# A four-layer graph network on one core: where a block's edge sums are transposed, convolved and added to the nodes

**Trace summary.** How to read it: one execution, slowest core, us unless ns; L and a number is a source line. 1 busy time by engine, 2 the same in 40 slices (tenths; PEclk the granted TensorE clock), 3 DMA queues, 4 the chain that set the end, 5 groups by cost and what they waited for, 6 DMA issues and landing times. The chain is left out here.

```text
span 6074.4 us, 106768 instructions
## 1 busy us (share of the span) xinstructions
PE 4632.9 (76%) x21924; PEld 2783.7 (46%) x21925; DVE 3001.8 (49%) x7144; ACT 1650.5 (27%) x5170; POOL 3920.9 (65%) x3399
## 2 busy tenths in 40 slices
PE   3888888776666666666399997777878678888885
PEld 2444434435445554544277774333333344444443
DVE  4444444334444444444499995444444344444443
ACT  1333333321111111111022222333333223333331
POOL 0777777507888888888444432777777337777771
PEclk9888888886666666666577666888888879999997
DMA  4222222325656655655300001222222212222222
GB/s 123 77 78 77 78 76 78 81 84 91 87 86 87 88 86 87 87 85 86 72 0 0 0 0 34 75 76 74 76 75 74 72 49 76 75 76 76 74 76 71
DMA packets 438835, 428.64 MB, mean 71 GB/s; under 512 B 128216, under 2 KB 368008, under 8 KB 438680
## 3 DMA queue, kind: packets, MB, share of 16 engines
q0 software_dynamic: 233856, 266.94, 23.9%
q1 hardware_dynamic: 174310, 132.91, 7.9%
q10 hardware_dynamic: 30642, 28.52, 1.5%
HBM read 317.16 MB, written 110.87 MB: 70 GB/s over the span
## 5 line engine op out<-in xcount | busy, mean ns | idle before, releaser
L578 POOL DMA_INDIRECT gathered<-table,idx_slot x2448 | 2324.7, 950 | 1150.4 <-issue 1116.6
L560 POOL DMA_INDIRECT copy<-gathered,idx_slot x808 | 1308.0, 1619 | 451.2 <-ACT gathered L728 233.8
L747 ACT ACTIVATE ebuf<-ps,mask_k 128x96 f32<-128x96 f32 (+1 forms) x3030 | 750.0, 339 | 1114.7 <-PE ps L897 1104.5
L904 PE MATMUL ps<-ebuf 128*128 128x448 f32 (+1 forms) x1512 | 860.4, 655 | 111.8 <-ACT ebuf L747 72.0
L1345 DVE TENSOR_TENSOR ebuf<-ps,gathered 128x256 f32<-128x256 f32 x606 | 257.2, 425 | 1291.3 <-POOLq L576 1096.2
L886 PE MATMUL ps<-w,hidT 64*128 64x192 f32 (+1 forms) x4872 | 772.5, 380 | 4.4 <-ACT hidT L703 4.4
L886 PEld LDWEIGHTS ps<-w,hidT 64*128 64x128 f32 (+1 forms) x4872 | 579.0, 209 | 371.6 <-issue 331.0
L897 PE MATMUL ps<-ebuf 128*32 128x320 f32 x4848 | 468.7, 460 | 236.6 <-DVE ebuf L1355 236.1
L1350 DVE TENSOR_TENSOR ebuf<-ps,gathered 128x384 f32<-128x384 f32 x1212 | 612.5, 546 | 0.0
L926 PE MATMUL ps<-ebuf 128*120 128x128 f32 x1616 | 342.8, 379 | 335.7 <-DVE ebuf L1291 335.6
L878 PE MATMUL ps<-attr,w 128*128 128x256 f32 (+1 forms) x1224 | 548.5, 533 | 38.8 <-DMA attr<-in_a8T 14.5
(11 more groups left out here) (267 smaller groups left out, 5581.9 us busy)
## 6 DMA issues: line engine op xcount, KB each, us to landing
ebuf<-src_rows SPq DMA_DIRECT2D x202, 256.0 KB, 3.6
gathered<-table,idx_slot POOLq DMA_INDIRECT x2448
ebuf<-table SPq DMA_DIRECT2D x202, 75.0 KB, 2.1
copy<-gathered,idx_slot POOLq DMA_INDIRECT x808, 3.4
agg<-agg_stage ACTq DMA_DIRECT2D x50, 224.0 KB
agg_in<-agg SPq DMA_DIRECT2D x50, 224.0 KB, 2.7
table<-ebuf SPq DMA_DIRECT2D x25, 400.0 KB, 2.3
copy<-aggT ACTq DMA_DIRECT2D x8, 1040.0 KB
```

The costliest lines, as they stand in the source:

```text
L560: pool.indirect_dma_start(copies[j][:, :], bass.IndirectOffsetOnAxis(ap=idx_slot[:, s0:s0 + 1], axis=0), gathered[:, h, j, :], None, compu ...
L578: pool.indirect_dma_start(gathered[:, h, j, 0:D], None, table[l][:, :], bass.IndirectOffsetOnAxis(ap=idx_slot[:, h * BT + j:h * BT + j + 1 ...
L747: last = nc.scalar.activation(stage[:, a, c1:c1 + V * m].rearrange("p (m c) -> p m c", c=V), win_chunks[:, c0:c0 + step * (m - 1) + 1:step ...
L904: mm(ps_node[:, 0:wagg], s2[:, a, :], stage[:, a, 0:wagg], start=False, stop=False)\
```

**Old kernel.**

| | us |
|---|---|
| median of 3 runs | 6068.0 (6064.13 to 6073.07) |
| profiled execution | 6076.16, span 6074.4 |
| PE busy | 4632.9 (76%) |
| DVE busy | 3001.8 (49%) |
| ACT busy | 1650.5 (27%) |
| POOL busy | 3920.9 (65%) |
| gathers of layers 0, 2, 3 (L578, POOL) | 2448, mean 950 ns |
| scatters of layer 1 (L560, POOL) | 808, mean 1619 ns |

**Reference program.**

```python
w = relu(edge_length_embedded @ W_fc1) @ W_fc2        # per edge, 192 weights
y = linear(x)[edge_src]                               # gather of 160 features per edge
m = products of w, y and edge_attr                    # per edge
s = segment_sum(m, edge_dst)                          # 32 x 14 = 448 sums per node
x = layernorm(x + self_linear(x) * a + (s @ W_l2) * a)
```

**Modification.** The DRAM buffer, its stores and loads, and the two barriers behind the loop go in layers 0, 2 and 3. Instead, at the start of block b's iteration TensorE transposes block b-1's sums straight from `agg_stage` into the eighth PSUM bank and ScalarE evicts them; at its end TensorE convolves them into the window's bank and ScalarE evicts the result to `conv_all`. In layers 0 and 3 VectorE updates block b-2's nodes at the end of block b's iteration and takes their statistics at once; the self part is added to x already in `publish`. In layer 0 the edge count goes through the convolution as a 162nd column. The first block (on VectorE the first two, in layers 0 and 3) is peeled out of the loop.

```diff
-        agg_dram = {l: scratch(f"agg{l}", (NB * P, CNT_COL + 4)) for l in FC}
...
@@ scalar
+                    def transposed(b):
+                        act.wait_ge(nsem["aT_ps"], past + b + 1)
+                        act.wait_ge(nsem["conv_ps"], past + b + 1)
+                        nc.scalar.activation(aggT[:, 0, 0:384], banks[7][:, 0:384], ACT.Copy)
+                        rows = chunks[l][3]
+                        nc.scalar.activation(aggT[0:rows, 0, 384:512], banks[7][0:rows, 384:512], ACT.Copy)\
+                            .then_inc(nsem["aT"], 1)
+                    def convolved(b):
+                        act.wait_ge(nsem["conv_ps"], past + b + 2)
+                        nc.scalar.activation(conv_all[:, ds(b, 1), 0:CW], ps_win[:, 0:CW].unsqueeze(1), ACT.Copy)\
+                            .then_inc(nsem["conv"], 1)
+                    def block_edges(b, first):
...
+                        if first > 0:
+                            transposed(b - 1)
                         with act.Fori(0, np_) as p:
...
                         act.wait_ge(asem["agg_closed"], past + b + 1)
-                        act.wait_ge(asem["agg_stored"], b * 16 + (16 * past + 16))
                         nc.scalar.activation(agg_stage[:, 0:w], ps_node[:, 0:w], ACT.Copy)\
                             .then_inc(asem["agg_out"], 1)
-                        act.wait_ge(asem["agg_out"], past + b + 2)
-                        act.dma_start(agg_dram[l][ds(b * P, P), 0:w], agg_stage[:, 0:w])\
-                            .then_inc(asem["agg_stored"], 16)
+                        if first > 0:
+                            convolved(b - 1)
+                    blocks(act, 1, block_edges)
+                    transposed(NB - 1)
+                    convolved(NB - 1)
@@ tensor
+                def transposed(b):
+                    pe.wait_ge(nsem["aT"], past + b + 1)
+                    for c, rows in enumerate(chunks[l]):
+                        last = tr(banks[7][0:rows, P * c:P * c + P], agg_stage[:, P * c:P * c + rows], ident[:, :])
+                    last.then_inc(nsem["aT_ps"], 1)
+                def convolved(b):
+                    pe.wait_ge(nsem["aT"], past + b + 2)
+                    for c, rows in enumerate(chunks[l]):
+                        last = mm(ps_win[:, 0:CW], aggT[0:rows, 0, P * c:P * c + P], wconv[l][0:rows, c, :],
+                                  start=(c == 0), stop=(c == 3))
+                    last.then_inc(nsem["conv_ps"], 1)
...
                         pe.wait_ge(asem["agg_out"], past + b + 1)
                         mm(ps_node[:, 0:wagg], zeros_bf[:, 0:P], zeros_bf[:, 0:wagg], start=True, stop=False)
+                        if first > 0:
+                            transposed(b - 1)
...
                                     pe.wait_ge(q["hot_ready"], g + 1)
+                                    if a == 0 and first > 0:
+                                        pe.wait_ge(nsem["conv"], past + b)
                                     window(a)
...
+                        if first > 0:
+                            convolved(b - 1)
@@ vector
+                    def update(b):
+                        u0 = b * 5
+                        x, conv = x_all[:, ds(b, 1), :], conv_all[:, ds(b, 1), :]
+                        dve.wait_ge(nsem["conv"], past + b + 2)
+                        if l == 0:
...
+                            v.scalar_tensor_tensor(x, conv[:, :, 0:D], col(1), x, ALU.mult, ALU.add)\
+                                .then_inc(upd_own, 1)
+                            dve.wait_ge(upd_own, u0 + 5)
+                        else:
+                            v.scalar_tensor_tensor(x, conv[:, :, 0:D], av[:, ds(b, 1)], x, ALU.mult, ALU.add)\
+                                .then_inc(upd_own, 1)
+                            dve.wait_ge(upd_own, b + (NB * 5 + 1))
+                        v.bn_stats(stats[:, ds(b, 1), :], x).then_inc(stats_sem, 1)
...
+                        if l != 2 and first == 2:
+                            update(b - 2)
+                    blocks(dve, 0 if l == 2 else 2, block_edges)
+                    if l != 2:
+                        update(NB - 2)
+                        update(NB - 1)
```

More of the change, by code:

```diff
@@ L201, in gnn_kernel @@
         w2 = {l: sb(f"w2_{l}", [P, 2 * WW]) for l in FC}
-        wconv = {l: sb(f"wconv_{l}", [P, 4, 161]) for l in FC}
+        wconv = {l: sb(f"wconv_{l}", [P, 4, CW]) for l in FC}
         wnode = sb("wnode", [P, KW + 1, D])
@@ L302, in gnn_kernel @@
         sems = {}
-        asem = {n: sem(n) for n in ("agg_closed", "agg_out", "agg_stored", "node_ids", "pass_ids")}
+        asem = {n: sem(n) for n in ("agg_closed", "agg_out", "pass_ids")}
         for l in range(4):
@@ L315, in gnn_kernel @@
         nsem = {n: sem("n_" + n) for n in ("aT_ps", "aT", "conv_ps", "conv", "func_in", "func_out")}
-        nsem["in"] = [sem(f"n_in{k}") for k in range(U)]
         nsem["copies_in"] = [sem(f"n_copies_in{k}") for k in range(U)]
@@ L327, in gnn_kernel @@
         bil_own = sem("bil_own")
+        upd_own = sem("upd_own")
         def table_reg(eng, row, b, hi):
@@ L352, in gnn_kernel @@
                             (q["step_done"], 1), (q["fold_done"], 1)]
-        credits += [(asem["agg_out"], 1)]
-        credits += [(nsem[n], U) for n in ("aT", "conv", "conv_ps", "summed")]
+        credits += [(asem["agg_out"], 1), (nsem["conv"], 1), (nsem["aT"], 1), (nsem["conv_ps"], 1)]
+        credits += [(nsem["summed"], U)]
         credits += [(psem[n], U) for n in ("xT_ps", "xT", "out_ps", "row", "row2", "back")]
@@ L362, in pair_end @@
             return min(k // 2 * 2 + 2, U)
-        def conv_end(k):
-            return 3 if k < 3 else U
         MAXB = NB * (TA // BT)
@@ L376, in passes1, with blocks @@
             return eng.value_load(tab_p[0:1, 1:2], min_val=1, max_val=MAXG1)
-        chunks = [128, 128, 128, 64]
+        chunks = {l: (128, 128, 128, 65 if l == 0 else 64) for l in FC}
+        def blocks(eng, peel, body):
+            for b in range(peel):
+                body(b, b)
+            with eng.Fori(peel, NB) as b:
+                body(b, peel)
         @block.sync
@@ L478, in _ @@
                     sp.sem_inc(go, 1)
[L479 to L485, removed]
+                if l == 1:
+                    barrier(sp, "sp")
+                    with sp.Fori(0, NB // U) as u:
+                        for k in range(U):
                             sp.wait_ge(nsem["summed"], u * U + k + 1)
@@ L594, in _ @@
                         pool.sem_inc(q["landed"], 1)
-                barrier(pool, "pool")
-                barrier(pool, "pool")
                 if l == 1:
+                    barrier(pool, "pool")
+                    barrier(pool, "pool")
                     z = bsem
@@ L688, in body @@
                             nc.scalar.activation(row1[:, k, 3 * D:KW * D], y[:, 0:2 * D], ACT.Copy).then_inc(q["row2"], 1)
-                        if l > 0:
+                        if l in (1, 2):
                             nc.scalar.activation(x_all[:, ds(u * U + k, 1), :], xs[:, k:k + 1, :], ACT.Copy)\
@@ L711, in _ @@
                     hidden()
-                if l == 0:
-                    act.dma_start(agg_dram[l][0:P, 0:NB], av[:, :]).then_inc(asem["agg_stored"], 16)
                 if l == 1:
@@ L732, in _ @@
                     np_ = passes(act)
-                    with act.Fori(0, NB) as b:
+                    past = NB * (l - (l > 1))
+                    w = CNT_COL + 1 if l == 0 else CNT_COL
+                    def transposed(b):
[10 more added lines that the diff above has]
+                    def block_edges(b, first):
                         n = table_reg(act, 0, b, MAXB)
                         base = table_reg(act, 1, b, MAXB)
+                        if first > 0:
+                            transposed(b - 1)
                         with act.Fori(0, np_) as p:
@@ L755, in _ @@
                                     last.then_inc(q["stage_ready"], 1)
-                        past = NB * (l - (l > 1))
                         act.wait_ge(asem["agg_closed"], past + b + 1)
-                        act.wait_ge(asem["agg_stored"], b * 16 + (16 * past + 16))
-                        w = CNT_COL + 1 if l == 0 else CNT_COL
                         nc.scalar.activation(agg_stage[:, 0:w], ps_node[:, 0:w], ACT.Copy)\
                             .then_inc(asem["agg_out"], 1)
-                        act.wait_ge(asem["agg_out"], past + b + 2)
-                        act.dma_start(agg_dram[l][ds(b * P, P), 0:w], agg_stage[:, 0:w])\
-                            .then_inc(asem["agg_stored"], 16)
-                    act.wait_ge(asem["agg_stored"], 16 * (past + NB) + 16)
-                barrier(act, "act")
-                r = nsem
[L769 to L777, removed]
+                        if first > 0:
[3 more added lines that the diff above has]
+                    convolved(NB - 1)
+                r = nsem
```

(109 more changed lines are left out.)

**Outcome.** The kernel now needs 4.1% less time.

| | before | after |
|---|---|---|
| median, us | 6066.07 (4 runs) | 5817.25 (4 runs, 5812.76 to 5822.29) |
| ratio | | 0.9592, 95% interval 0.9577 to 0.9608 |
| profiled execution, us | 6076.16, span 6074.4 | 5822.29, span 5820.5 |
| PE busy, us | 4632.9 (x21924) | 4481.3 (x21924) |
| DVE busy, us | 3001.8 | 2978.3 |

A forecast was written before the change was run, and what follows sets the result against it. The prediction took GpSimd's gathers to bound the edge loops of layers 0, 2 and 3. Savings behind the loops of 88 + 88 + 64 = 240 us, with 2 us allowed at boundaries, led to 5830 us, range 5812 to 5870.

The forecast's parts named there:

- the loops keep their length: Edge loops of layers 0, 2, 3: a layer's 816 GpSimd gathers take about 1,025 us, which the change leaves as is.
- the convolution falls into the wait for the copy-out: At the 75 block boundaries: the moved convolution falls into the wait for the copy-out; no size of its own.
- 2 us in all for delays at the boundaries: Block boundaries in the loops: each longer by 1 to 2 us should be absorbed; 2 us allowed in all.
- 240 us go behind the loops: After the loops of layers 3, 0 and 2, where GpSimd has nothing to do: saved 88 + 88 + 64 = 240 us.
- one block's chain: What stays behind each loop, eviction to update: with exit leftovers 7.5 us in layer 3, 9 in layer 0, 6.5 in layer 2.
- the leftovers of the loop's exit: Behind the loops of layers 3, 0, 2: included in the 7.5, 9 and 6.5 us estimates, without a size of their own.
- the 5830 us forecast: Whole kernel: predicted time 5830 us, range 5812 to 5870; faster 0.96, same 0.01, slower 0.03.
- the 238 forecast: Whole kernel: net saving, from 240 us saved behind the loops and 2 us allowed for the boundaries.
- The strongest way to the other side: Boundaries not absorbed: 72 delays of 3.5 us bring back 252 us, time 6080 us; no separate chance, slower 0.03.

**Why the time fell by 249 us, and where the forecast was off.**

The main cause: the transposing, convolving, updating and taking of statistics of 24 of 25 blocks left three stretches in which GpSimd, which sets the time of the loops, stood idle, and went into those loops. The three stretches fell from 262.7 us to 15.6 us, by 247.0 us, while the gathers of these layers spanned 3071.4 us instead of 3066.7. Of the 262.7 us, 51.4 were the update and statistics of layers 0 and 3; some 17 of these, their self part, did not go into a loop but into an operation that was there already, in the publication of the table ahead of each of the two layers. The rest of the 262.7 us were the copy-out, reload, barriers, transposes, convolutions and their evictions.

Point by point:

- That the loops keep their length was right. The gathers still come every 1.26 us (238 in 300 us, before 239). This holds beyond what the change put there: with the transposes done twelve times over, 4.8 us more TensorE at each of 72 boundaries, the gathers span 3079.7 us, 5.6 us more than in the old order on the same chip, and the whole kernel took 5847.1 us in its one run, where a full charge would have made it 346 us (72 x 4.8) longer.
- That the convolution falls into the wait for the copy-out was right in part: in the boundary of layer 3 shown it ended 1.4 us after the copy-out. The forecast allowed 2 us in all for delays at the boundaries. The gathers spanned 4.7 us more, but not by delay: their own busy time rose by 4.8 us (2329.5 after 2324.7), and no gap between two of them is above 0.32 us.
- That 240 us go behind the loops was right in kind and 7 us too low: one block's chain was put at 7.5, 9 and 6.5 us (layers 3, 0, 2) and took 5.4, 5.7 and 4.6. Which term was too large cannot be told, as the forecast gave the leftovers of the loop's exit no size of their own. In layer 3 they measured 0.65 us: the last transposes start at 5797.06, behind the convolution of the block before, with the copy-out done at 5796.41; the update of that block runs while the last block's sums are evicted.
- That the time came out 13 us below the 5830 us forecast is in part luck. Between the two traces the span fell by 253.9 us. The change itself accounts for 242.3 of them, near the 238 forecast; 11.2 more lie in layer 1, which the change does not touch.
- The strongest way to the other side, 3.5 us of delay at each boundary, did not come: the longest gap ahead of a gather within a layer is 0.32 us, the usual gap of issue.
- Dropping the DRAM round trip is the small part. In the old order, with store and reload left out (the transposes fed with zeros), the kernel fell by 39.6 us of about 249 only, and the ends still took 85.6, 61.2 and 83.0 us (layers 0, 2, 3). The barriers stayed in that kernel: in layer 3 TensorE was idle for 7.4 us until the first of them was passed.
- The place of the update matters by itself. With the update and the statistics of layers 0 and 3 put behind the loop again, block by block, the time rose to 5902.3 us, about 76 us above the changed kernel, though its gathers spanned only 2 us less than those of a kernel with the updates in the loop, on the same chip. That is not the update's share of the gain: over all nodes at once, as in the kernel before, it took 51.4 us with the self part.

The Trainium skill, "Perfetto Trace Analysis", section "Optimization Strategy", says that a kernel whose most loaded engine changes over time may gain from interleaving its regimes; this case agrees: a gather-bound loop and a serial end became one loop, and the ends shrank by 247 us. The Trainium skill, "Perfetto Trace Analysis", section "Identifying the Most-Contended Engine", also warns that TensorE's busy share is a poor measure of how near it is to its limit. The warning fits here, though the reason that the Trainium skill gives there is that pipelined instructions look smaller in a trace, and what these rows show beside the busy time is the granted clock. In 300 us of layer 0's loop TensorE was busy for 254 us with 1357 matmuls before, at a granted clock of 0.85, and for 251 us with 1438 matmuls after, at 0.92; twelve-fold transposes made it 273 us with 1754 matmuls, at 0.94, and the gathers in that stretch numbered 239, 238 and 238.

**What to carry to other kernels.**

Look for stretches in which the engine that bounds the rest of the kernel stands idle. Here moving the work out of them saved 247 us, and the gathers of the loops that took it in spanned less than 6 us more. To see whether a loop has room for more, look at the gaps of the engine that bounds it (here none of its gathers started later), not only at the busy share of the engine that takes the work. Do not take a buffer in DRAM between two stages for the cause by its looks: taking it away and leaving the order gave about a sixth of the gain.

**What the hardware showed beside this.**

TensorE was busy for 151.6 us less (4481.3 after 4632.9 us) with the same 21924 matmuls. In the stages behind the three loops it was busy for 153 us less, with some 850 matmuls fewer; in the three loops, with 855 more, for 3 us more. The sums of the messages, one and the same product, took 604 ns on average instead of 655. The granted clock of the gather-bound loop of layer 0 rose from 0.85 to 0.92 of the full 2.4 GHz in the stretch of 300 to 600 us. On the chip of the experiments it was 0.85 there in the old order without DRAM, 0.89 with the moved work and also with four-fold transposes, and 0.94 with twelve-fold ones. These are means over a stretch between its two levels, 1.2 and 2.4 GHz. So on one chip, where TensorE was given more to do in the same loop, it stood at the upper level for as much of the time or more.

Six small VectorE operations that depend on each other, the update of one block of layer 0 with its statistics, took 1.6 us for the last block of the kernel after, in straight code, and came every 2.5 us in a loop over blocks, with the same operations of 0.15 to 0.39 us each. What makes up the difference is not shown.
